# Retention: high and low value columns of a head as one stationary operand of 65 columns

**Trace summary.** One profiled execution on the slowest core, in us unless ns is written; L12 is line 12 of the kernel. 1 busy time (PEld: TensorE's weight loads), 2 busy tenths in 40 slices (PEclk: granted clock), 3 DMA queues, 4 the chain that ended last, 5 costly groups with the idle time before them and its releaser, 6 DMA issues. The chain is left out here.

```text
span 4427.8 us, 86273 instructions
## 1 busy us (share of the span) xinstructions
PE 4148.8 (94%) x27584; PEld 3674.1 (83%) x27584; DVE 2984.5 (67%) x6946; ACT 2561.1 (58%) x7152; POOL 2201.1 (50%) x2334
## 2 busy tenths in 40 slices
PE   5999999999999987999999999999969999999998
PEld 4888888888888876889888988888858888888887
DVE  5888888888888886666666666666644444444444
ACT  4777777777777763344444444444436666666665
POOL 5556555655556522554454455545534444444443
PEclk9999999999999998999999999999969999999999
DMA  3433344334433434444544444444430111111111
GB/s 108 103 91 85 91 108 100 85 85 104 108 86 85 96 75 144 102 102 107 122 100 98 115 115 102 95 121 109 102 110 27 41 36 40 38 41 36 40 38 36
DMA packets 156248, 379.27 MB, mean 86 GB/s; under 512 B 32212, under 2 KB 36948, under 8 KB 154388
## 3 DMA queue, kind: packets, MB, share of 16 engines
q1 hardware_dynamic: 156196, 378.62, 33.8%
HBM read 126.84 MB, written 50.86 MB: 40 GB/s over the span
## 5 line engine op out<-in xcount | busy, mean ns | idle before, releaser
L1612 DVE TENSOR_TENSOR e_diff<-e_recon_bank,e_xT 128x512 f32<-128x512 f32 x512 | 332.8, 688 | 596.8 <-PE e_recon_bank L47 572.9
L963 ACT ACTIVATE r_sT_hi<-r_scores 128x384 fp32r<-128x384 f32 x512 | 251.4, 491 | 696.3 <-DVE r_scores L1075 696.3
L1564 ACT ACTIVATE e_diff<-e_diff,e_dcol 128x256 f32<-128x256 f32 x1024 | 509.0, 499 | 221.0 <-DVE e_diff L1612 221.0
L1075 DVE TENSOR_TENSOR r_scores<-r_scores,r_mtab 128x256 f32<-128x256 f32 x512 | 219.7, 429 | 379.0 <-PE r_scores L1225 379.0
L373 ACT ACTIVATE a_prob<-a_scores,a_nmax 128x256 f32<-128x256 f32 x512 | 242.0, 473 | 289.1 <-DVE a_nmax L435 289.0
L442 DVE TENSOR_SCALAR a_prob<-a_prob,a_rden 128x256 f32<-128x256 f32 (+1 forms) x1024 | 394.4, 427 | 18.1
L45 PE MATMUL a_proj<-a_w_hi,a_xt_hi 128*128 128x512 f32 x768 | 322.4, 420 | 73.8 <-DVE a_w_lo L524 32.1
L307 POOL TENSOR_TENSOR a_rstd<-a_var,a_power 128x16 f32<-128x16 f32 x128 | 373.1, 2915 | 10.0
L1527 POOL TENSOR_TENSOR e_h_hi<-e_h,e_ones 128x256 fp32r<-128x256 f32 x256 | 159.2, 622 | 418.0 <-ACT e_h L1557 418.0
L1083 DVE TENSOR_TENSOR r_sT_lo<-r_scores,r_sT_hi 128x384 fp32r<-128x384 f32 x512 | 282.2, 551 | 68.6 <-ACT r_sT_hi L963 65.2
L45 PE MATMUL e_recon_bank<-e_h_hi,e_dec_hi 128*128 128x256 f32 x1024 | 295.0, 288 | 34.4 <-POOL e_h_lo L1529 34.2
(11 more groups left out here) (215 smaller groups left out, 15054.3 us busy)
## 6 DMA issues: line engine op xcount, KB each, us to landing
a_stack<-a_qkT_hi SPq DMA_DIRECT2D x512, 128.0 KB, 2.5
r_stack<-r_qkT_hi SPq DMA_DIRECT2D x512, 128.0 KB, 2.4
r_xbuf<-x SPq DMA_DIRECT2D x65, 512.0 KB, 7.1
a_stack<-a_qkT_lo SPq DMA_DIRECT2D x256, 128.0 KB, 2.5
r_stack<-r_qkT_lo SPq DMA_DIRECT2D x256, 128.0 KB, 2.4
a_xt_raw<-xT SPq DMA_DIRECT2D x33, 512.0 KB, 6.6
r_ct_raw<-ctxT SPq DMA_DIRECT2D x33, 512.0 KB, 6.9
a_xtok<-x SPq DMA_DIRECT2D x32, 512.0 KB, 7.5
```

What stands on the lines that cost most here:

```text
L963: act.activation(sT_hi[:, k], SB[k][:, 0:3 * P], ACT.Copy).then_inc(s_shi, 1)
L1075: dve.tensor_tensor(diagonal, diagonal, mtab[:].unsqueeze(1).broadcast_to([P, 2, P]), ALU.mult).then_inc(s_dec, 1)
L1564: last = act.activation(diff[:, k, c * T:(c + 1) * T], diff[:, k, c * T:(c + 1) * T], ACT.Square, bias=dcol[:, at:at + 1], accum_out=sq[:, ...
L1612: dve.tensor_tensor(diff[:, k], RB[k][:], xT[:, par, 2 * k:2 * k + 2].rearrange("p c t -> p (c t)"), ALU.subtract).then_inc(s_diff, 1)
```

**Timings so far.**

- median of 3 runs: 4432.29 us (4429.34 to 4432.67)
- profiled execution: 4429.64 us, span 4427.8 us
- TensorE matmul / weight load busy: 4148.8 us (94%) / 3674.1 us (83%)
- VectorE, ScalarE, GpSimd busy: 2984.5, 2561.1, 2201.1 us
- values' products of retention: from 1723.3 to 3266.9 us, 1024 of each of three kinds
- ScalarE's copies of their rows (L969): 256, 32x512, median 591 ns
- VectorE, mask L1075 / low part L1083: 512 of each, mean 429 / 551 ns

**Reference program.**

```python
q, k, v = (einsum('bld,hde->bhle', y, W) for y, W in ((x, W_Q), (ctx, W_K), (ctx, W_V)))
q, k = xpos(q), xpos(k)                        # rotate pairs of features
sim = einsum('bhnd,bhsd->bhns', q, k) * decay_mask
ret = einsum('bhns,bhsd->bhnd', sim, v)        # the product that the change touches
ret = (ret - mean(ret)) / sqrt(var(ret) + eps) # per head and token
x = layernorm(x + (ret * silu(x @ g_w.T + g_b)) @ out_w.T + out_b)
```

**Modification.** The high and low value columns of a head now stand side by side in one tile, `v_pack`. Each product takes one head's 32 high, 32 low and one further column as its stationary operand, and multiplies it with the high and with the low part of the scores: four matmuls for a head in place of six. Its result has the high columns' product in rows 0 to 31 and the low columns' in rows 32 to 63. ScalarE copies rows 32 to 63 to a tile `low`, one slot earlier than it copied the result before; VectorE adds rows 0 to 31 and `low` into `ret`, in the slot of the former copy. The product low x low is now part of the sum.

```diff
-        v_hi = sb("v_hi", [P, 2, TT, D], F32R)
-        v_lo = sb("v_lo", [P, 2, TT, D], F32R)
+        v_pack = sb("v_pack", [P, 2, TT * HEADS * 2 * S + 2], F32R)
+        v_parts = [v_pack[:, par, 0:TT * HEADS * 2 * S].rearrange("p (t h s) -> p t h s", t=TT, h=HEADS) for par in range(2)]
+        low = sb("low", [S, 2, 2 * T])
...
-        OUT_SLOTS = {4: 0, 6: 1, 8: 2, 10: 3, 12: 4, 14: 5, 0: 6, 2: 7}
+        OUT_SLOTS = {3: 0, 5: 1, 7: 2, 9: 3, 11: 4, 13: 5, 15: 6, 1: 7}
+        SUM_SLOTS = {4: 0, 6: 1, 8: 2, 10: 3, 12: 4, 14: 5, 0: 6, 2: 7}
...
             def value_hi(hj, par, t):
                 act.wait_ge(s_v, 2 * (2 * hj + par) + t + 1)
-                act.activation(v_hi[:, par, t], PB[t][:], ACT.Copy).then_inc(s_vhi, 1)
+                act.activation(v_parts[par][:, t, :, 0:S], heads(PB[t]), ACT.Copy).then_inc(s_vhi, 1)
...
-            def out(hj, par, p):
+            def low_rows(hj, par, p):
 
                 act.wait_ge(s_o, 8 * (2 * hj + par) + p + 1)
-                rows, c = slice(S * (p // 2), S * (p // 2) + S), 2 * (p % 2)
-                act.activation(ret[rows, par, c:c + 2].rearrange("p c t -> p (c t)"), OB[p % 2][rows, :], ACT.Copy).then_inc(s_ret, 1)
+                act.activation(low[:, p % 2], OB[p % 2][S:2 * S, :], ACT.Copy).then_inc(s_low, 1)
...
             def value_lo(hj, par, t):
                 dve.wait_ge(s_vhi, 2 * (2 * hj + par) + t + 1)
-                dve.tensor_tensor(v_lo[:, par, t], PB[t][:], v_hi[:, par, t].bitcast(F32), ALU.subtract).then_inc(s_vlo, 1)
+                dve.tensor_tensor(v_parts[par][:, t, :, S:2 * S], heads(PB[t]), v_parts[par][:, t, :, 0:S].bitcast(F32),
+                                  ALU.subtract).then_inc(s_vlo, 1)
...
+            def out_sum(hj, par, p):
+                dve.wait_ge(s_low, 8 * (2 * hj + par) + p + 1)
+                rows, c = slice(S * (p // 2), S * (p // 2) + S), 2 * (p % 2)
+                dve.tensor_tensor(ret[rows, par, c:c + 2].rearrange("p c t -> p (c t)"), OB[p % 2][0:S, :], low[:, p % 2],
+                                  ALU.add).then_inc(s_ret, 1)
...
                     if here:
                         causal_scores(16 * i + s, s % 2)
+                    if s in SUM_SLOTS and (prev or s > 2) and (here or s <= 2):
+                        out_sum(*((hj, par) if s > 2 else before(hj, par)), SUM_SLOTS[s])
...
             def values(g, par, s, k):
 
-                c, out = s % C, OB[s // 2 % 2][:, s % 2 * T:s % 2 * T + T]
-                fs = slice(c * P, (c + 1) * P)
+                out = OB[s // 2 % 2][0:2 * S + 1, s % 2 * T:s % 2 * T + T]
+                head = HC * (s % C) + s // C
+                early, late = (v_pack[:, par, 2 * S * (HEADS * t + head):2 * S * (HEADS * t + head) + 2 * S + 1] for t in range(TT))
                 pe.wait_ge(s_slo, g + 1)
-                split_product(pe, out, [(v_hi[:, par, 0, fs], v_lo[:, par, 0, fs])],
-                              [(sT_hi[:, k, 0:T], sT_lo[:, k, 0:T])], stop=False)
-                last = split_product(pe, out[:, P:T], [(v_hi[:, par, 1, fs], v_lo[:, par, 1, fs])],
-                                     [(sT_hi[:, k, T:T + P], sT_lo[:, k, T:T + P])], start=False)
+                pe.matmul(out, early, sT_hi[:, k, 0:T], start=True, stop=False, skip_group_check=True)
+                pe.matmul(out, early, sT_lo[:, k, 0:T], start=False, stop=False, skip_group_check=True)
+                pe.matmul(out[:, P:T], late, sT_hi[:, k, T:T + P], start=False, stop=False, skip_group_check=True)
+                last = pe.matmul(out[:, P:T], late, sT_lo[:, k, T:T + P], start=False, stop=True, skip_group_check=True)
```

More of the change, by code:

```diff
@@ L737, in retention @@
                  "rot_parts rotated k_decayed qk_transposed qk_hi qk_lo v_projected v_hi v_lo x_turned x_hi x_lo gate_projected gate "
-                 "scores decayed s_hi s_lo out_pair ret rsq gated var_sums var_decayed var_eps root rstd rstd_turned normed "
+                 "scores decayed s_hi s_lo out_pair low_rows ret rsq gated var_sums var_decayed var_eps root rstd rstd_turned normed "
                  "out_hi out_lo united biased residual ln_stats ln_mean_var ln_eps ln_rstd ln_done stored")
@@ L742, in retention @@
          s_rp, s_rot, s_kdec, s_qkT, s_qkhi, s_qklo, s_v, s_vhi, s_vlo, s_xT, s_xhi, s_xlo, s_g, s_gate,
-         s_sc, s_dec, s_shi, s_slo, s_o, s_ret, s_rsq, s_gated, s_var, s_vd, s_ve, s_root, s_rstd, s_rT, s_norm,
+         s_sc, s_dec, s_shi, s_slo, s_o, s_low, s_ret, s_rsq, s_gated, s_var, s_vd, s_ve, s_root, s_rstd, s_rT, s_norm,
          s_ohi, s_olo, s_u, s_biased, s_res, s_st, s_mv, s_le, s_lr, s_ln, s_store) = (s[n] for n in names.split())
@@ L848, in _ @@
             pool.memset(one[:], 1.0).then_inc(s_power, 1)
+            pool.memset(v_pack[:, :, TT * HEADS * 2 * S:].bitcast(F32), 0.0).then_inc(s_power, 1)
             def split_ct(hj, par, c):
@@ L923, in step @@
                         split_ct(hj + 1, par, (11, 12, 13, 15).index(s))
-            pool.wait_ge(s_power, 3)
+            pool.wait_ge(s_power, 4)
             for c in range(C):
@@ L988, in step @@
                         sim_hi(16 * i + s, s % 2)
-                    if s in OUT_SLOTS and (prev or s > 2) and (here or s <= 2):
-                        out(*((hj, par) if s > 2 else before(hj, par)), OUT_SLOTS[s])
+                    if s in OUT_SLOTS and (prev or s > 1) and (here or s <= 1):
+                        low_rows(*((hj, par) if s > 1 else before(hj, par)), OUT_SLOTS[s])
                     if prev and s == 2:
@@ L1338, in step @@
                         project_gate(k)
+            pe.wait_ge(s_power, 4)
             pe.wait_ge(s_ctlo, C)
```

**Forecast.** The prediction took TensorE to bound the kernel: 5.6 us per item saved, less 3.4 to 3.8 us of new waits for VectorE, leaves about 1.9 us, x 32 = 60 us. Forecast 4372 us, range 4325 to 4422.

**Outcome.** The kernel now needs 1.1% less time.

The changed kernel takes 4381.69 us (median of 4 runs, 4380.10 to 4382.67) against 4430.93 us for the kernel before on the same chip: ratio 0.9888, 95% interval 0.9871 to 0.9906, 49 us less. The profiled execution has a span of 4380.7 us.

A forecast was written before the change was run, and what follows sets the result against it.

The forecast's parts named there:

- TensorE sets the pace, and 5.6 us per item come off it: Values' product on TensorE, busy 596.5 of 600 us: a head falls from 0.70 to 0.35 us, 5.6 us per item.
- Loads of 65 columns take half the spacing: Weight loads of the values' product on TensorE: 137 ns for 65 columns, so spacing of 0.06 us, half of before.
- The sums take 681 ns each: Eight new additions per item on VectorE: 681 ns each, 5.4 us per item, about 38 us of work in all.
- New waits for VectorE of 3.4 to 3.8 us per item: TensorE waits for VectorE in light slots: 0.7 us before slot 6, 1.2 before slot 8, 1.3 around slot 12.
- The total: Whole kernel: about 1.9 us per item stays saved, x 32 = 60 us, giving 4372 us.
- The way to slower: VectorE's waits spread to most slots, take say 6.2 us per item, giving 4450 us; slower by over 0.2%: chance 0.08.

**Why the prediction was right, and where its terms were off.**

The main cause of the outcome: the values' product of a head takes TensorE 0.28 us less, mostly because four matmuls replace six, and this brings new waits on TensorE that give part of it back. Over 32 items its busy time fell by 133 us and its idle time rose by 82 us, and the kernel became 49 us faster. About 1.6 us per item of the new idle time are waits for VectorE's low part of the scores, and 1.0 us is a wait for the transfers that stack queries and keys.

The additions on VectorE ("sums") are behind both waits. The second comes from the place of one of them: with this one moved behind a split, all eight kept, the kernel became 32 us faster. Taking all eight sums away (and leaving the low columns' product out of the result) made it 30 us faster, and 39 us together with two waits on GpSimd that keep it from running beside two of VectorE's additions ("kept apart" below); there the wait for the low part, 1.6 us per item in the changed kernel, was 0.04 us. These two times are no clean price of the sums, since the edit also puts ScalarE's copy back into its later slot, which brought TensorE a wait of 0.7 us per item, and the waits on GpSimd brought another 0.7.

- **TensorE sets the pace, and 5.6 us per item come off it.** The first half held: it was busy 99% of the stretch from 2000 to 2600 us before the change. The size was too large. The prediction took 0.70 us per head, six times the usual distance of the weight loads, and put 0.35 us after it. From the first matmul of the head to the scores' it was 0.63 us before and is 0.35 us after; the saving is 0.28 us, 4.5 us per item, and the busy time fell by 4.16 us. Before the change the head's first load had started 0.23 us ahead of its matmul, beside the product before, and of the six distances from matmul to matmul two were 0.05 and 0.10 us in place of 0.12. The cost of a block is read on one row, from its first matmul to the next block's first, and not from a distance times a count.

- **Loads of 65 columns take half the spacing.** Predicted 137 ns for a load, measured 135 ns, against 188 ns for 128 columns; the products with 128 moving columns now start 0.06 us apart. With 128 stationary columns and the same four products the kernel was 13 us slower than the change, so most of the gain is in the number of products, 0.22 of 0.28 us per head. The Trainium skill, "TensorE: Matmul & The Clock Gate", section "LDWEIGHTS (loading the stationary operand)", says that the load's time follows the number of columns, columns / 1.2 in ns. The trace agrees in the slope: 63 columns fewer made it 53 ns shorter (63 / 1.2 = 52.5). It does not agree in the size: the formula gives 107 and 54 ns, the records have 188 and 135 ns, and the records decide.

- **The sums take 681 ns each.** They did, 681 ns in the median.

- **New waits for VectorE of 3.4 to 3.8 us per item.** TensorE's idle time rose by 2.57 us, and its places were partly others. Of the waits for VectorE's low part, TensorE had 0.70 us before slot 8 (1.2 predicted), 0.93 us before slot 12 (1.3 predicted around it) and none before slot 6 (0.7 predicted), where an item has 16 slots, one head in each. That is 1.6 us in all. Why they came out shorter was not tried.

- **A wait that the prediction did not have.** At slot 0 TensorE waits 1.0 us for the transfers that stack queries and keys. They start when VectorE's last split of an item ends, in slot 14, and the sum of that slot stood ahead of this split. With this sum moved behind the split and nothing else changed, the split started 0.84 us earlier, the wait fell to 0.05 us per item, and the kernel took 4346 us, 32 us less than the changed kernel by their differences to the kernel before. The step of the prediction that failed is that it followed only the chain from the scores to the values' product when it asked what stands behind a sum.

- **The total.** Predicted 5.6 - 3.7 = 1.9 us per item, measured 48.24 - 46.65 = 1.59 us, 4382 us against 4372 us. The saving was put too high by 1.1 to 1.4 us and the waits by about 1 us, and the two cancel. The direction and the main mechanism were right, one wait was missed, and that the total came out so close is in part luck.

- **The way to slower.** Waits that eat more than is saved were given as the strongest case against. The sums put on the kernel before, where TensorE sheds nothing, cost 110 us, and with GpSimd kept apart 49 us. At the first price the change would have been near that case. In the changed kernel the collision behind it, VectorE's addition held up beside GpSimd, hardly occurs: the addition that took 2.79 us there takes 0.80 us.

What stays open: with the four products, no sums and GpSimd kept apart, TensorE still sat idle for 27.1 of 600 us, 2.05 us per item of 45.4 us. These waits are for ScalarE's copy to `ret` (0.7 us), GpSimd's spreading of the head factors (0.7 us), the split of the turned keys (0.5 us) and the transfers (0.2 us). The first two come at least in part from the edits. How much each is worth alone was not tried.

**What to carry to other kernels.**

When work moves from the engine that sets the pace to one that is two thirds busy, what stands behind it in that engine's order can matter more than its amount: here one of eight equal additions, moved by one place, gave back 32 us, and taking away all eight gave back 30. Look for operations that release a transfer, since its chain (here six issues and the landing) is needed much later: before the change TensorE waited for it once in 29 items. And an experiment that takes operations away or puts some in shifts all the others in time; look for engines that now collide, for new waits of the edit's own and for a lower granted clock before its time is taken for the price of what was changed.

**What the runs showed of the hardware.**

A VectorE addition with both inputs in SBUF, the on-chip memory that GpSimd works on too, takes 0.69 us for 128x512 elements. When it started while GpSimd ran one of certain operations, it ended 0.54 to 0.55 us after GpSimd's end, however long that took: 0.80, 1.00, 1.22, 1.57, 1.97 and 2.79 us. So it had waited for GpSimd. VectorE's 128x512 operations with an input in PSUM, the matmuls' result memory, kept their 0.68 us. The reverse shows too: GpSimd's addition of the bias took 2.37 us where VectorE stood waiting for it and 2.8 us where it started during VectorE's step. From the kernel before:

```profile
2117.31 5.44 POOL L880 TENSOR_TENSOR r_root<-r_veps,r_power 128x32 f32<-128x32 f32 x1
...
2119.41 0.69 DVE L1058 TENSOR_TENSOR r_gate<-r_gate,r_rot 128x512 f32<-128x512 f32 x1
...
2122.83 1.91 POOL L882 TENSOR_TENSOR r_rsq<-r_root,r_dtab 128x1024 f32<-128x1024 f32 x1
...
2124.06 1.22 DVE L1058 TENSOR_TENSOR r_gate<-r_gate,r_rot 128x512 f32<-128x512 f32 x1
...
2124.69 2.85 POOL L893 TENSOR_TENSOR r_xbuf<-r_xbuf,r_obias 128x1024 f32<-128x1024 f32 x1
```

The first two lines are an exception: beside GpSimd's power of 128x32 elements, 5.44 us long and with its inputs in SBUF as well, the addition was never stretched. The Trainium skill, "SBUF — State Buffer", section "SBUF: two separate sides", describes a port pair shared by the two engines, an exclusive lock held for a whole instruction, which VectorE needs when it reads two SBUF inputs and GpSimd's operation reads SBUF. The records agree for the stretched steps, and not for the power, where the rule as it stands would have held the addition back; there the measurement decides.

An operation with one tile of 128x512 in SBUF as its input (the scaling at the end of the layer normalisation) was stretched as well: 0.51 us in the one half of the items' tokens, 0.82 us in the other, where it started 0.07 us after the start of an operation of GpSimd and ended 0.28 us after its end (0.54 us in the kernel before, where it started later beside GpSimd).

Keeping the two engines apart by two waits made the kernel with six products and the sums 61 us faster. By estimate 16 us of that are TensorE's clock: without the two waits on GpSimd the granted clock was 0.50 (1.2 GHz) for 3.4 us in every third item, after TensorE had stood idle for 2.07 us, and with them it was 1.00 (2.4 GHz) throughout. The other items had the same idle time and no fall. The two waits made the kernel with the four products and no sums 9 us faster. The kernel before has the collision too, mildly: per item 0.5 us on the query rotations and 0.3 us on the key rotations, by the means of 953 and 846 ns against 692.
